# Value product in column tiles, softmax sums apart, ternary step on two engines, new orders

## What was changed

- The value product: `v_bd` (32 columns of values, no ones) is the stationary operand and 256 queries of probabilities are the moving one. A product writes 32 partitions, so four of them fill a bank's 128, and the result comes out transposed.
- The softmax sums: 32 products per sequence with `lanes`, a 32-column window of zeros and ones, over 64 queries each, gathered in 128 x 64 values.
- The reciprocals: VectorE takes them of the 128 x 64 values, GpSimd lays them out by quarter (`rec_bd`), two products with `slot_rows` spread them over the heads' rows. ScalarE copies the value product to SBUF, VectorE multiplies both into `o_tr`. The transposes of `o32` and their copies go.
- The ternary step: GpSimd compares (`ffn_above`), VectorE takes the minimum of two 16-bit tensors.
- The W_down threshold and total move into the FFN's stretch; the up and gate products rotate over five banks.
- The bias of the hidden product joins each tile's own group. The fillers go from 62 to 40 (38 to 23 ahead of the first transpose), and the orders of all engines change.

```diff
-        v_bd = sb("v_bd", [P, NB, GP, 2, HD + 1])
+        v_bd = sb("v_bd", [P, NB, GP, 2, HD])
         q_tr = sb("q_tr", [P, NB, NC, L])
         nmax, nm = sb("nmax", [P, NB * NT, NR, 4]), sb("nm", [P, NB * NT, NR, RW], bf16)
         nm_tr = sb("nm_tr", [P, NB, L], bf16)
         prob = sb("prob", [P, NB, NR, NC, L])
-        rec, o32 = sb("rec", [P, NB * NT, H]), sb("o32", [P, NB * NT, D])
+        lanes, quarter, slot = sb("lanes", [P, 62]), sb("quarter", [P, NQ]), sb("slot", [P, H])
+        slot_rows = sb("slot_rows", [P, GP, P])
+        rec, rec_bd = sb("rec", [P, NB, KS]), sb("rec_bd", [P, NB, NQ, KS])
+        pv_sb = sb("pv_sb", [P, NB, GP, L])
...
+        ps_pv = [K[b][:].rearrange("p (s l) -> p s l", s=GP) for b in range(NB)]
+        ps_den = [E[:, 0, 0:KS], Q[:, 2, 0:KS]]
+        ps_rec = [a.rearrange("p (s l) -> p s l", s=GP) for a in (E[:, 1, :], Q[:, 3, :])]
         ps_t = [[K[0], E[:, 0, :]], [K[1], Q[:, 3, :]]]
         ps_y = [[K[0][:, 0:D], K[0][:, D:2 * D]], [K[1][:, 0:D], Q[:, 3, 0:D]]]
-        ps_ug = [E[:, 1, :], Q[:, 0, :], Q[:, 1, :], Q[:, 2, :]]
-        NUG = len(ps_ug)
+        ring = [E[:, 1, :], E[:, 0, :], Q[:, 0, :], Q[:, 1, :], Q[:, 2, :]]
+        NUG = len(ring)
+        ug_bank = [n % 2 for n in range(UG2)] + [(n - UG2 + 2) % NUG for n in range(UG2, NB * NE)]
+        ug_last = [max([m for m in range(n) if ug_bank[m] == ug_bank[n]], default=-1) for n in range(NB * NE)]
+        ps_ug = [ring[k] for k in ug_bank]
+        ps_sum = [K[0][:, 0:2], K[0][:, 0:1]]
...
-                for b in seqs:
-                    for t in tiles:
-                        mm(ps_all[b][t][:, QKV:WALL], small_sb[:, 1:2].to_broadcast([P, P]), id_f[:, 0:HID], start=True, stop=True)
-
-            def keys_values_hidden(b, t):
-
+
+            def keys_values_hidden(b, t, busy=0):
+
+                keep_busy(ps_all[b][t], busy)
                 if b + t == 0:
                     pe.wait_ge(S["wkv_in"], 32)
                 o = ps_all[b][t][:, D:WALL]
                 pe.wait_ge(S[f"x_tr_set{b}"], t + 1)
                 for c in range(NC):
-                    last = mm(o, x_tr[:, b, c, t * P:(t + 1) * P], w_sb[:, c, D:WALL], start=False, stop=(c == NC - 1),
-                              skip_group_check=True)
-                last.then_inc(S[f"hid_done{b}"], 1)
+                    mm(o, x_tr[:, b, c, t * P:(t + 1) * P], w_sb[:, c, D:WALL], start=(c == 0), stop=False, skip_group_check=True)
+                if b + t == 0:
+                    pe.wait_ge(S["small_in"], 16)
+                mm(ps_all[b][t][:, QKV:WALL], small_sb[:, 1:2].to_broadcast([P, P]), id_f[:, 0:HID], start=False, stop=True,
+                   skip_group_check=True).then_inc(S[f"hid_done{b}"], 1)
...
             def ffn_totals(lo, hi, busy=0):
                 b = 0 if lo == 0 else 1
-                pe.wait_ge(S[f"block_set{b}"], 3)
-                keep_busy(K[b], busy)
+                if b == 0:
+                    pe.wait_ge(S["block_set0"], 3)
+                else:
+                    pe.wait_ge(S["x2_hi0"], 1)
+                    pe.wait_ge(S["x2_lo0"], 1)
+                keep_busy(K[0], busy)
                 pe.wait_ge(S["f_sum"], hi)
-                mm(K[b][:, 0:hi - lo], ones[:], fsum[:, lo:hi], start=True, stop=True).then_inc(S["f_tot"], 1)
+                mm(ps_sum[b], ones[:], fsum[:, lo:hi], start=True, stop=True).then_inc(S["f_tot"], 1)
...
             def max_transpose(b, busy=0):
-                pe.wait_ge(S["f_thr"], b + 1)
+                if b == 0:
+                    pe.wait_ge(S["f_thr"], 1)
+                    pe.wait_ge(S["id_b_set"], 1)
+                else:
+                    pe.wait_ge(S["block_set1"], 3)
                 keep_busy(K[b], busy)
...
-            def attend(b, t, r, busy=0):
-                if r == 0:
-                    if t == 0:
-                        pe.wait_ge(S[f"nm_tr_set{b}"], 1)
-                    elif b == 0:
+            def attend(b, s, busy=0):
+
+                o = ps_pv[b]
+                if s == 0:
+                    pe.wait_ge(S[f"nm_tr_set{b}"], 1)
+                    pe.wait_ge(S[f"block_set{b}"], 3)
+                    keep_busy(K[b], busy)
+                for i in range(NJ):
+                    r = s * NJ + i
+                    pe.wait_ge(S[f"prob_set{b}"], r + 1)
+                    for c in range(NC):
+                        j = c * NJ + i
+                        last = mm(o[j * RW:(j + 1) * RW, s, :], v_bd[:, b, s].rearrange("p g d -> p (g d)"), prob[:, b, r, c, :],
+                                  start=True, stop=True)
+                last.then_inc(S[f"pv_done{b}"], 1)
+
+            def denominators(b, s, busy=0):
+
+                o = ps_den[b]
+                if s == 0:
+                    if b == 0:
                         pe.wait_ge(S["q_tr_set1"], 1)
+                        pe.wait_ge(S["tables_set"], 1)
                     else:
-                        pe.wait_ge(S["prob_set1"], NR)
-                o = ps_t[b][t]
-                if r == 0:
-                    keep_busy(o, busy)
-                    pe.wait_ge(S["v_ones"], 1)
-                    pe.wait_ge(S[f"block_set{b}"], 3)
-                pe.wait_ge(S[f"prob_set{b}"], r + 1)
-                for c in range(NC):
-                    at = ((r // NJ * NC + c) * NJ + r % NJ) * 2 * (HD + 1)
-                    last = mm(o[:, at:at + 2 * (HD + 1)], prob[:, b, r, c, t * P:(t + 1) * P],
-                              v_bd[:, b, r // NJ].rearrange("p g d -> p (g d)"), start=True, stop=True)
-                if r == NR - 1:
-                    last.then_inc(S[f"pv_done{b}"], 1)
-
-            def out_transpose(b, t, busy=0):
-                pe.wait_ge(S[f"o_set{b}"], 2 * t + 2)
-                o = ps_t[b][t]
-                for c in range(NC):
-                    last = tr(o[:, c * P:(c + 1) * P], o32[:, b * NT + t, c * P:(c + 1) * P], id_f[:])
-                last.then_inc(S[f"ot_done{b}"], 1)
+                        pe.wait_ge(S["prob_set1"], 3)
+                    keep_busy(E[:, 0, :] if b == 0 else Q[:, 2, :], busy)
+                for i in range(NJ):
+                    r = s * NJ + i
+                    pe.wait_ge(S[f"prob_set{b}"], r + 1)
+                    for c in range(NC):
+                        h = (s * NC + c) * NJ + i
+                        for q in range(NQ):
+                            last = mm(o[q * RW:(q + 1) * RW, :], lanes[:, 30 - 2 * h:62 - 2 * h], prob[:, b, r, c, q * KS:(q + 1) * KS],
+                                      start=(s + i + c == 0), stop=(h == H // 2 - 1), skip_group_check=True)
+                if s == GP - 1:
+                    last.then_inc(S[f"den_done{b}"], 1)
+
+            def spread_reciprocals(b, busy=0):
+
+                if b == 0:
+                    pe.wait_ge(S["q_tr_set1"], NT)
+                    pe.wait_ge(S["rows_set"], 1)
+                else:
+                    pe.wait_ge(S["prob_set1"], NR)
+                keep_busy(E[:, 1, :] if b == 0 else Q[:, 3, :], busy)
+                pe.wait_ge(S[f"spread_set{b}"], 1)
+                for s in range(GP):
+                    last = mm(ps_rec[b][:, s, :], slot_rows[:, s],
+                              rec_bd[:, b].rearrange("p q l -> p (q l)"), start=True, stop=True)
+                last.then_inc(S[f"rb_done{b}"], 1)
...
             def up_gate(b, e, busy=0):
                 n = b * NE + e
-                if n == 0:
-                    pe.wait_ge(S["q_tr_set1"], NT)
-                elif n < NUG:
-                    pe.wait_ge(S["prob_set1"], n)
+                k, m = ug_bank[n], ug_last[n]
+                if m >= 0:
+                    pe.wait_ge(S[f"h_set{m // NE}"], m % NE + 1)
+                elif k == 0:
+                    pe.wait_ge(S["o_tr_set0"], NT)
+                elif k == 1:
+                    pe.wait_ge(S["x2_hi0"], NT)
+                    pe.wait_ge(S["x2_lo0"], NT)
+                elif k < NUG - 1:
+                    pe.wait_ge(S["prob_set1"], k - 1)
                 else:
-                    pe.wait_ge(S[f"h_set{(n - NUG) // NE}"], (n - NUG) % NE + 1)
-                o = ps_ug[n % NUG]
+                    pe.wait_ge(S["rec_set1"], 1)
+                o = ps_ug[n]
                 keep_busy(o, busy)
...
-            warm_up(20)
-            x_transpose(0, 0, busy=18)
+            warm_up(14)
+            x_transpose(0, 0, busy=9)
+            x_transpose(0, 1)
             importance_weights()
-            x_transpose(0, 1)
             keys_values_hidden(0, 0)
             keys_values_hidden(0, 1)
             queries(0, 0)
             x_transpose(1, 0)
             importance_row(0)
+            queries(0, 1)
             x_transpose(1, 1)
-            queries(0, 1)
             keys_values_hidden(1, 0)
             keys_values_hidden(1, 1)
+            queries(1, 0)
             query_transpose(0, 0)
-            queries(1, 0)
+            query_transpose(0, 1)
             gather(0)
```

(263 more changed lines are left out.)

5 lines of the change are left out of this document (1 added, 4 removed).

## What the kernel has to compute

```python
x = x + attn(layernorm(x), Wq, Wkv, Wo, W1, b1, W2, b2)     # x: 16 x 256 x 256, float32
x = x + ffn(layernorm(x), W_up, W_gate, W_down)

# attn: 16 query heads and 4 key heads of 16, keys from 64 chosen tokens of 256
imp = (gelu(x @ W1 + b1) @ W2 + b2)[..., 0]
idx = sort(top_k(imp, 64))
k, v = split(x[idx] @ Wkv); k = rope(k, idx); q = rope(x @ Wq)
scores = where(idx > query, -1e9, q @ k.T * 0.25)
attn = softmax(scores) * sigmoid(imp[idx])                  # gates the keys
out = (attn @ v) @ Wo

# ffn: 256 -> 1024 -> 256
def ternary_quant(w):
    scale = mean(abs(w)) + 1e-8
    return clip(round(w / scale), -1, 1) * scale
hidden = silu(x @ quant(W_up).T) * (x @ quant(W_gate).T)
out = hidden @ quant(W_down).T
```

## The kernel as it stood

| | |
|---|---|
| time, median of 3 runs | 70.52 us (70.46 to 70.55) |
| profiled execution | 70.43 us, span 68.7 us, cores 67.8 to 68.7 us |
| granted TensorE clock, by core | 0.992 to 1.000 |
| busy: TensorE, VectorE, ScalarE, GpSimd | 63.1, 44.6, 42.9, 31.7 us |
| chain that ended last | TensorE 81%, VectorE 6%, GpSimd 6% |
| fillers (line 187) in bank Q, in bank K | 40 in 7.3 us, 22 in 2.8 us |
| VectorE's ternary step (line 865) | 6 of 1.285 us |
| ScalarE's exponentials (line 593) | 8 of 0.604 us |

### Its profile

The page is one execution under the profiler, slowest core; times in us unless marked ns, Lnnn a source line. Parts: engine busy times, 40 slices in busy tenths (PEclk is TensorE's granted clock), DMA queues, the critical chain, the costliest instruction groups (busy, mean ns, idle before and its releaser), DMA issues.

```text
span 68.7 us, 1689 instructions; the slowest of 8 cores (67.8 to 68.7 us)
## 1 busy us (share of the span) xinstructions
PE 63.1 (92%) x622; PEld 53.0 (77%) x622; DVE 44.6 (65%) x126; ACT 42.9 (62%) x94; POOL 31.7 (46%) x72
## 2 busy tenths in 40 slices
PE   3999999999996999999999989999989999999900
PEld 2777999997685579899649988998868888988800
DVE  1792623799669989549796894898977455515040
ACT  0390133869979999939539968668637888820000
POOL 6971293465583100000257600695897777770000
PEclk9999999999999999999999999999999999999997
DMA  0679999999200000000000000000000000000322
GB/s 0 200 166 218 249 300 308 349 365 344 76 0 0 5 0 14 0 0 10 0 0 0 0 5 0 0 10 0 0 0 0 0 0 0 10 0 26 127 71 82
DMA packets 4038, 5.04 MB, mean 73 GB/s; under 512 B 702, under 2 KB 3518, under 8 KB 4030
## 3 DMA queue, kind: packets, MB, share of 16 engines
q1 hardware_dynamic: 3536, 4.74, 22.6%
q10 hardware_dynamic: 494, 0.20, 1.1%
HBM read 4.41 MB, written 0.52 MB: 72 GB/s over the span
## 4 chain that ended last, share of the span: by engine, by line
PE 81%; DVE 6%; POOL 6%; issue 2%; DVEq 1%; ACT 1%; POOLq 0%
PE Q L419 11%; PE Q L187 10%; PE K L433 8%; PE K L187 4%; PE E L419 4%; PE Q L313 3%; PE Q L339 3%; POOL xh L1013 3%; PE K L388 3%; PE E L369 3%; PE E L244 3%; PE Q L244 3%; PE K L369 2%; PE Q L433 2%; PE Q L222 2%; PE E L222 2%
## 5 line engine op out<-in xcount | busy, mean ns | idle before, releaser
L1076 POOL TENSOR_TENSOR h_s<-h,h_s 128x256 f16<-128x256 f32 x16 | 11.6, 733 | 2.8 <-ACT h_s L627 2.7
L419 PE MATMUL Q<-x_tr,ffn_q 128*128 128x256 f16 x96 | 11.3, 273 | 0.0
L419 PEld LDWEIGHTS Q<-x_tr,ffn_q 128*128 128x128 f16 x96 | 9.4, 99 | 1.1
L187 PE MATMUL Q<-fill 128*128 128x256 bf16 x40 | 7.3, 365 | 1.2 <-POOL fill L1079 1.2
L865 DVE SCALAR_TENSOR_TENSOR ffn_q<-ffn_raw,fhalf,ffn_sign 128x1024 f16<-128x1024 f32 x6 | 7.7, 1285 | 0.0
L187 PEld LDWEIGHTS Q<-fill 128*128 128x128 bf16 x40 | 5.2, 131 | 2.9 <-POOL fill L1079 1.2
L876 DVE SCALAR_TENSOR_TENSOR h<-ha,h_down,Q 128x256 f32<-128x256 f32 x12 | 5.6, 478 | 2.5 <-ACT ha L621 2.4
L627 ACT CAST h_s<-h 128x256 f16<-128x256 f32 x16 | 6.3, 399 | 1.0 <-DVE h L876 1.0
L433 PE MATMUL K<-ffn_q,h_s 128*128 128x256 f16 x48 | 6.7, 273 | 0.0
L621 ACT ACTIVATE ha<-Q,silu_scale 128x256 f32<-128x256 f32 x12 | 5.7, 474 | 1.3 <-PE Q L419 0.4
L1071 POOL TENSOR_TENSOR nm<-nmax,nm 128x16 bf16<-128x16 f32 x4 | 0.8, 219 | 11.3 <-DVE nm L806 11.3
(11 more groups left out here) (170 smaller groups left out, 138.3 us busy)
## 6 DMA issues: line engine op xcount, KB each, us to landing
ffn_raw<-in_wu SPq DMA_DIRECT2D x1, 1024.0 KB, 9.2
ffn_raw<-in_wg SPq DMA_DIRECT2D x1, 1024.0 KB, 11.4
ffn_raw<-in_wd SPq DMA_DIRECT2D x1, 1024.0 KB, 13.8
out<-y SPq DMA_DIRECT2D x4, 128.0 KB, 2.2
x_sb<-in_x SPq DMA_DIRECT2D x1, 256.0 KB, 5.5
w_sb<-in_wq SPq DMA_DIRECT2D x1, 256.0 KB, 5.6
wo_sb<-in_wo SPq DMA_DIRECT2D x1, 256.0 KB, 13.7
x_sb<-in_x SPq DMA_DIRECT2D x1, 128.0 KB, 2.4
```

What stands on the lines that cost most here:

```text
L187: mm(o[:, 0:L], fill[:, 0:P], fill[:], start=True, stop=True)
L419: last = mm(o[:, u * L:(u + 1) * L], ffn_q[:, u, c * FE + e * P:c * FE + (e + 1) * P], x2_tr[:, b, c, s, :], start=(c + s == 0), stop=(c + ...
L1076: g.tensor_tensor(h_s[:, b, e, 1, :], h32[:, n % NHB, :], h_s[:, b, e, 0, :], ALU.subtract).then_inc(S[f"h_lo{b}"], 1)
```

## Timing with the edit

New time over old: 1.190, so slower.

The change makes the kernel slower: 85.51 us (median of 4 runs, 83.44 to 86.66) against 70.53 us in the same comparison. In two of the four runs, the profiled one among them, one die ran longer at a lower clock; the ratio of 1.190 (95% interval 1.175 to 1.206) is that of the other two, 83.44 and 84.63 us, whose mean is 84.04 us. The slowdown is thus 13.5 us.

A forecast was written before the change was run, and what follows sets the result against it. The prediction took TensorE, 81% of the chain of waits, to bound the kernel: 70.5 - 1.6 (start) - 0.8 (value product) - 0.8 (later fillers) + 0.9 (new waits) = 68.2 us, range 66.9 to 69.9.

The forecast's parts named there:

- The value product: Value product, sums and spreading of reciprocals, replacing the old product and transposes: 7.4 us become 6.6, 0.8 us saved.
- charge for new waits: Between a sequence's last exponential and its projection, reciprocal, GpSimd multiply, spread and VectorE multiply: 0.9 us given back.
- joins the same path: GpSimd comparison joins the path from last exponential to projection, while VectorE loses about half of each 1.3 us ternary step.
- strongest way to slower: Sums' small products don't overlap between column tiles: 0.05 us each, 6.4 us instead of 2.6; slower overall had chance 0.11.
- The 72 us given for that case: Kernel time if the sums don't overlap and the weights' transfers hold up the start's gain: about 72 us.
- the start's 1.6 us: Ahead of the first transpose, 23 fillers for 38 end near 5.2 us, not 8.11; 1.6 of 2.9 us come through.
- the 1.6 us counted as saved: Two savings of 0.8 us each: the value product with sums and spreading, and the fewer later fillers.
- fewer later fillers: Fillers after the start go from 24 to 17, at 0.12 us each: another 0.8 us saved.
- save 0.7: Forecast without the start: 0.8 us saved by the value product, 0.8 by later fillers, 0.9 given back for new waits.
- the second sequence's input and the key weights: Limits on the start's gain: that input lands only at 7.47 us, and the key weights must be there too.

## Looking back

### Why the prediction was wrong

**The main cause.** The forecast was 68.2 us with faster as the likely side; the kernel takes 85.51 us against 70.53, and 13.5 us more than before by the two runs that the ratio is taken from. What did it is the GpSimd half of the split ternary step: a `tensor_scalar` with is_gt over 128 x 1024 float32 elements takes 3.70 us there, and there are six. With add in its place and nothing else altered, the instruction takes 1.12 us and the kernel 69.91 us; with max it is 3.70 us again and 83.48 us. The comparison put into the old kernel alone makes that 81.35 us from 70.29. The clock, told below, adds to this cause and does not stand beside it.

**The step that failed** is the forecast's charge for new waits: 0.9 us for everything, with the remark that the GpSimd comparison "joins the same path". The comparison had been given no duration at all. No row of the kernel before has GpSimd comparing 1024 elements, and its nearest rows are additions and multiplications. Measured, the comparisons alone put 20.3 us on the chain of waits (5.58 + 7.38 + 7.38). They replace VectorE steps of 1.285 us each, which stood beside TensorE's work.

**Why so much of it comes through.** GpSimd runs its list in order, and the first four comparisons, 14.8 us, stand ahead of the spreading of the reciprocals and of the second sequence's maxima. With these put first the kernel is no faster (87.76 us, 81.9 to 82.7 us on the cores with a clock above 0.91): then the first normalisation waits. The up and gate products need four of them and the down products the rest, so in neither of these two orders do they hide behind other work.

**The clock adds to it.** In the wait TensorE works 0.26 us of 8, and the next 8 us have a mean granted clock of 0.61. Four instructions that spread the reciprocals take 2.08 us there and 1.15 in the kernel with add, the score product takes 2.02 us instead of 1.07, and behind the second wait sixteen up and gate instructions take 3.31 instead of 1.75. These three groups alone are 3.4 us longer, an estimate from below of what the clock adds on the profiled core; no run separated it from the wait. By the Trainium skill, "TensorE: Matmul & The Clock Gate", Part 1, a gate lets only half of the pulses through when the engine has been idle; the trace agrees, as the fall comes in the hole. With max for the comparison the clock falls too, with add it stays between 0.993 and 1.000.

**The value product: sizes right, effect not.** The forecast priced the sums at 0.016 to 0.024 us an instruction and named their not overlapping as the strongest way to slower. They took 0.89 us for 64, or 0.014 each, so this did not happen. (The 72 us given for that case are the forecast plus 3.8 us for the sums; without the start's 1.6 us, as it says, they would be 73.6.) The product itself took 0.57 us for 8, or 0.071 against 0.067, and the spread 1.15 us for 4, or 0.29 against 0.24. But the 1.6 us counted as saved by this and by fewer later fillers did not shorten the kernel. With the GpSimd step fast, TensorE was busy 60.0 us instead of 63.1, and the kernel took 69.91 instead of 70.29 us, though the start alone gives more than that (1.4 us), so the rest of the change costs about 1 us where the forecast had it save 0.7. TensorE now waits for VectorE's two maxima (2.37 us each time, where 1.23 was on the chain the first time) and for the spread of the second reciprocals. The step that failed here is to take every microsecond of TensorE's busy time for one of the kernel, because 81% of the chain was TensorE.

**The start held.** Forecast were 1.6 us from 15 fewer fillers. Putting them back cost 1.4 us (71.33 for 69.91), and the first maxima started 1.2 us later. The fillers end at 5.83 us and not near 5.2: the forecast took 0.17 us for each, but the first 12 of the old 38 had taken 2.54 us. What then holds up the start on the slowest core is a small transfer, for which TensorE waits 0.77 us in the kernel with add; the forecast had named the second sequence's input and the key weights.

**What the split was good for.** With the ternary step whole on VectorE and the rest of the change kept, the kernel takes 72.48 us, 2.6 more than with the split and a fast GpSimd operation. There a GpSimd normalisation beside VectorE's three-operand step took 1.60 us instead of 0.55 with TensorE waiting for it, and the clock fell behind that wait; that this makes up the 2.6 us is not shown. How the whole would do with a comparison made some other way was not tried.

### What to carry to other kernels

Before work is moved to another engine, find a row with that operation on that engine, in that size; the price of another operation is no guide, as add and is_gt in the same instruction differ by 3.3 times here. Where the profile has none, the forecast's range has to hold the worst case times the count, and the list of that engine shows what stands behind it. And an engine with 81% of the chain gives back its busy time only as long as the others keep ahead of it: look at what each of its steps would wait for if it came a microsecond sooner.

### What the runs showed of the hardware

- GpSimd's `tensor_scalar`, 128 x 1024 float32 to float16, operation pairs with mult: add 1.12 us, is_gt 3.70 us, max 3.70 us, the comparison between 3.70 and 3.73 us in the kernel after, over stretches in which VectorE works and in which it stands idle. By the Trainium skill, "GPSIMD Engine Reference", section 4.1, GpSimd is roughly at line rate with one input; an estimate from its 1.2 GHz (section 1) and 128 float32 elements a cycle (section 3), one for each partition, is 0.85 us. The add is a third above it; for is_gt and max the measurement decides, at 3.6 ns an element.
- VectorE's minimum of two float16 tensors of 1024 columns takes 0.68 to 0.73 us in the kernel after; in the old kernel with the comparison on GpSimd, two of six took 1.53 us, both beside a comparison. By the Trainium skill, "VectorE: DVE Perf Modes", the perf-mode tier table, `tensor_tensor` runs at twice the rate in 16 bits (1,224 ns for 2,048 elements); half of that is an estimate of 0.61 us, and the 0.68 us agree to about a tenth.
- Float32 products with 32 stationary columns in four column tiles: 64 instructions of 64 columns in 0.89 us, 8 of 256 columns in 0.57 us, both at a granted clock of 1.00.
